# Graph network on 128-node blocks: an equality search 416 edges back instead of 288, one block of extra columns fewer, and block counts by TensorE

## The chip, the cores and the metric

The kernel runs on one core of one Trainium2 chip, as one program with one launch. The metric is the device time of that program in microseconds, the median of several executions. The engines are called TensorE (PE in the profile; PEld is its weight load), VectorE (DVE), ScalarE (ACT), GpSimd (POOL) and SyncE (SP); DVEq, POOLq and SPq are the queues of instructions that aren't arithmetic (DMA issues, register work). [...]

## The reference, cut to what matters

The input is x (6250 nodes x 128), and a list of 106,250 edges (src, dst), sorted by dst, in which each edge stands in both directions and each node has a loop. Five stages gather over these edges:

```
h = x @ lin_w.T
for i in range(3):                        # three layers
    m   = h @ weight[i]
    agg = segment_sum(m[src], dst, N)
    h   = gru_cell(agg, h, ...)
x = layernorm(x + h)
...                                       # hypergraph layer on x[row], x[col]
e    = leaky_relu(s1[src] + s2[dst])      # attention over the neighbours
attn = exp(e - max) / segment_sum(...)
x = layernorm(x + relu(segment_sum(attn * mapped[dst], src)))
edge_new = mlp([x[src], x[dst]])          # a small network on every edge
x = layernorm(x + (x + mlp([x, segment_sum(edge_new, dst)])))
```

## The kernel before

**Matrices in place of gathers.** Sums over neighbours are computed as products with a dense matrix of edge multiplicities. NP = 6656 columns are NBP = 52 blocks of 128: NB = 49 blocks hold the 6250 nodes, and EXT_BLOCKS = 3 more hold "extra" columns. The matrix is written by scattering one cell for each edge: GpSimd sends, column by column, 128 cell values to 128 addresses (L1754, 832 scatters). If the same (src, dst) pair occurs twice, two scatters would fall on one cell, so an edge that has its equal less than a given distance ahead is counted and its value raised by one for each; and since sorting leaves equal pairs apart by at most the length of a node's edge list, a node with more edges than that distance is broken up: every RUN = 289 edges at most one edge moves its node's cells to a column (and row) of the extra blocks. There are at most (E-1)/RUN = 367 of these, and 3 x 128 = 384 columns for them.

**Preparation.** The edges lie as 128 x 832, in SL = 8 slabs of 128 x 104. Each slab is compared with the HALO = RUN - 1 = 288 edges ahead of it. VectorE builds TRIES = 24 comparisons a slab (same_keys, L2504 to L2513): each compares the slab's own 104 keys with SHIFTS = 12 shifted windows of the halo, 1248 columns of 0 or 1, into one of four buffers eq. TensorE adds each up twice, through an identity matrix (same_keys, L2142 to L2151): three products of 416 columns onto a bank that gathers, for each edge, the equals behind it, and twelve products of 104 columns onto another bank at an offset that moves by one column a shift, which gathers the equals ahead (up to SLW + HALO = 392 columns, one bank). These twelve take their offset from a register, since the tries stand in a loop of four tries an iteration (`turns`, which writes the first iteration out and loops over the rest). The columns that reach beyond the slab are the spill (L2612), which products with shifted identity matrices pass to the next partition (the loop over BACK, 3 offsets; GpSimd makes two matrices for an offset, L1681). `halo` fetches the keys of the following partitions in the same way (TensorE L2103, VectorE L2493).

Then follow the slot keys, the first rows h0, and the count of edges in each of VB = 128 virtual blocks: VectorE compares the 832 block numbers of a partition with b, sums the row with the same instruction, b from 0 to 127 (count_block, L2701 to L2712), in a loop of two masks; one product with a vector of ones adds up the partitions (L2210). The sums give the numbers of tiles, addresses and due times (sums_asked, sums_given) and end in `need_ready`, on which SP's queue begins to load matrix tiles.

**Six matrix passes.** A pass computes for GROUPS = 13 groups of GW = 512 columns the product over all NBP = 52 blocks k, in TURNS = 13 turns of KT = 4 tiles, from a ring of four loaded tile buffers. In the first pass (first_pass, first_pe) the order is FIRST_ORDER, 12 groups, then the extra rows of these in turns of their own (blocks 49 to 51; m from 1 to KT), then the last group; SP loads a group's tiles when the scattered units that they need have been written (group_there, L617). In the fm mode (passes 1, 2, 3 and the scaled pass 4; matrix_pe, L862 to L937) every block k is two products of 512 columns, an upper and a lower part. In the group with the extra columns (n = 0) a tile of an extra row has only `cut` = 128 columns (L905). In the att mode (the attention pass) every block is four products of 130 columns (L912). VectorE takes each group out of PSUM (L959), and casts and rest run on ScalarE and VectorE. Beside passes 1 and 2 GpSimd scatters a second table (L1814), and beside the attention pass and behind it, it gathers the rows of the edge network (L1182).

**What sets the order.** Each engine runs its own list in the order of the program, and semaphores couple them: same_ready and same_used (comparison and sums), halo_given, spill_ready, cells_ready (a slab's cells are there, GpSimd may scatter), masked (count), consts (GpSimd's constants, the second release ahead of the first products), tile_landed, tile_used and group_out.

## Time and profile before

| what | us |
| --- | --- |
| runs of the kernel before | 4449.68, 4444.3, 4443.11 |
| their median | 4444.3 |
| the profiled execution | 4449.57 |
| its span | 4447.8 |
| first slab's cells scattered from | 86.6 |
| last spill copy (eighth slab) | 460.9 |
| first tile load of the first pass | 698.5 |
| last group of the first pass taken out | 1217.2 |

Of the span PE is busy 86% (3809.3 us), PEld 71%, DVE 75%, POOL 58% and ACT 52%; the mean granted clock of TensorE is 0.931 of full speed. Busy shares are means over stages that differ much: in the first 700 us the matrix product hasn't begun, and DMA is at rest for most of it. Every row below is read together with the stretch that it comes from. The chain of work that ended last gives 15% to PE, 11% to POOL and 5% to issue; PE's part of it is the attention pass, L913, with 13%.

### The profile page before, as it was taken

The page shows a single profiled execution, that of the slowest core. Times are in us where ns is not written, and L with a number is a line of the kernel's source. Part 1 is how long each engine was busy: PE and PEld are TensorE (multiplying, and loading weights), DVE is VectorE, ACT ScalarE, POOL GpSimd, SP SyncE. Part 2 cuts the span into 40 slices and gives each one's busy share as a digit, 9 for nine tenths or more (in the row PEclk, how much of TensorE's full clock was granted, in tenths as well). Part 3 has the DMA queues.
Part 4 walks back from the last instruction along what each step waited for, and adds up shares of the span by engine and source line. Part 5 has one row for each costly group of instructions (what it writes and reads, how often), then busy time and mean ns, then how long its engine had stood idle before and what let it go on. Part 6 is the DMA issues. An engine that isn't in the chain of part 4 may idle for free. (4 is left out here: it accounts for less than half of the span.)

```text
span 4447.8 us, 85851 instructions
## 1 busy us (share of the span) xinstructions
PE 3809.3 (86%) x24420; PEld 3170.6 (71%) x24481; DVE 3338.7 (75%) x7908; ACT 2332.4 (52%) x3120; POOL 2563.6 (58%) x2609
## 2 busy tenths in 40 slices
PE   5888507998889998999699899969999998888876
PEld 3566306777677776777588678758999997777775
DVE  6887897997888878887876643466888777777766
ACT  0000304665555555554555555558888865666655
POOL 3777777777477777777770000000147777777772
PEclk8899758999999999999899899979999998999988
DMA  9930006999928872886288888604566766777863
GB/s 381 373 119 1 3 0 244 369 369 318 307 66 276 269 234 90 289 274 190 87 294 298 199 278 298 227 1 131 158 205 227 242 200 218 245 231 245 258 211 123
DMA packets 372190, 950.50 MB, mean 214 GB/s; under 512 B 114634, under 2 KB 138300, under 8 KB 365251
## 3 DMA queue, kind: packets, MB, share of 16 engines
q1 hardware_dynamic: 225090, 656.12, 45.0%
q10 hardware_dynamic: 58609, 180.13, 10.7%
q0 software_dynamic: 88208, 110.81, 8.8%
q8 instruction: 136, 2.23, 0.2%
q14 instruction: 147, 1.20, 0.1%
HBM read 704.02 MB, written 242.80 MB: 213 GB/s over the span
## 5 line engine op out<-in xcount | busy, mean ns | idle before, releaser
L1814 POOL DMA_INDIRECT edges_halves<-local,gather_idx x832 | 851.1, 1023 | 299.6 <-issue 253.3
L1754 POOL DMA_INDIRECT adj_t<-cell_val,cell_at x832 | 814.6, 979 | 320.9 <-issue 320.9
L906 PE MATMUL ps<-tiles_r,stage_r 128*128 128x512 f32 x2028 | 809.3, 399 | 41.9 <-ACT tiles_r L837 22.4
L1182 POOL DMA_INDIRECT x_fm<-table,gather_idx x288 | 309.3, 1074 | 818.2 <-DMA table<-cell_at 676.6
L837 ACT CAST tiles_r<-onehot 128x1024 fp32r<-128x1024 f16 x338 | 354.5, 1050 | 298.1 <-DMA onehot<-adj_t 160.0
L906 PEld LDWEIGHTS ps<-tiles_r,stage_r 128*128 128x128 f32 x2028 | 385.0, 190 | 151.3 <-DVE tiles_r L1085 24.7
L740 DVE TENSOR_SCALAR_CACHE_REDUCE big<-ps 128x512 f16<-128x512 f16 (+2 forms) x724 | 429.9, 652 | 73.6 <-PE ps L692 62.1
L913 PE MATMUL ps<-stage,big 128*128 128x130 f32 x4046 | 466.8, 277 | 13.8 <-DVE big L1075 10.9
L913 PEld LDWEIGHTS ps<-stage,big 128*128 128x128 f32 x4046 | 461.5, 193 | 14.5 <-issue 10.6
L793 ACT ACTIVATE big<-big,cols,stage 128x512 f32 (+1 forms) x508 | 371.4, 803 | 64.4 <-PE ps L913 48.9
L908 PE MATMUL ps<-tiles_r,lower_r 128*128 128x512 f32 x1016 | 400.9, 395 | 0.0
L908 PE MATMUL ps<-tiles_r,lower_late 128*128 128x512 f32 x1012 | 398.8, 394 | 0.0
L1279 PE MATMUL ps<-big,stage 128*128 x1920 | 268.3, 298 | 104.5 <-ACT stage L1228 44.2
L1314 DVE TENSOR_TENSOR stage<-ps,big 128x128 f32<-128x128 f32 x960 | 203.4, 283 | 184.5 <-PE ps L1279 103.3
L1279 PEld LDWEIGHTS ps<-big,stage 128*128 128x128 f32 x1920 | 246.4, 208 | 132.2 <-issue 131.8
L2128 PE MATMUL ps<-big,ident_h 128*128 128x104 bf16 (+1 forms) x2880 | 319.3, 248 | 9.3 <-issue 8.6
L1085 DVE CAST tiles_r<-onehot 128x1024 fp32r<-128x1024 f16 x338 | 245.8, 728 | 105.6 <-PE ps L908 92.1
L1182 POOL DMA_INDIRECT big<-table,gather_idx x272 | 261.4, 961 | 87.2 <-issue 81.1
L1182 POOL DMA_INDIRECT stage<-table,gather_idx x272 | 259.1, 953 | 82.9 <-issue 81.1
L2128 PEld LDWEIGHTS ps<-big,ident_h 128*128 128x128 bf16 x2880 | 228.8, 101 | 101.4 <-issue 17.0
L640 ACT CAST tiles_r<-onehot 128x2048 fp32r<-128x2048 f16 (+2 forms) x91 | 162.4, 1790 | 258.7 <-DMA onehot<-adj_t 229.5
L2511 DVE TENSOR_TENSOR big<-ps,stage 128x1248 bf16<-128x1248 f32 x192 | 271.1, 1453 | 27.6 <-PE ps L2128 26.7
(511 smaller groups left out, 8409.4 us busy)
## 6 DMA issues: line engine op xcount, KB each, us to landing
onehot<-adj_t SPq DMA_DIRECT2D x332, 512.0 KB
big<-adj_t SPq DMA_DIRECT2D x332, 512.0 KB
onehot<-adj_s SPq DMA_DIRECT2D x170, 512.0 KB
adj_t<-rows ACTq DMA_DIRECT2D x13, 6656.0 KB
adj_s<-big ACTq DMA_DIRECT2D x157, 512.0 KB
big<-edge_rows SPq DMA_DIRECT2D x120, 512.0 KB
big<-adj_s SPq DMA_DIRECT2D x84, 512.0 KB
x_fm<-adj_s SPq DMA_DIRECT2D x84, 512.0 KB
```

The source lines that it names most:

```text
L740: last = nc.vector.tensor_scalar(turned[turn % RING][:, j, of, :].rearrange("p m c -> p (m c)"), flips[turn % 2][:, j, of, :].rearrange("p ...
L793: nc.scalar.activation(tile32[s][:, m * GW:(m + 1) * GW], r_rows[:, bass.ds(g * GW, GW)], ACT.Relu, bias=col(MINUS_ONE), scale=stage_nm[:, ...
L837: nc.scalar.copy(tile_r[s][:, 0:TW // 2], raw_tile(p, s)[:, 0:TW // 2]).then_inc(S("cast_act"), 1)
L906: nc.tensor.matmul(psum_fm(p, n)[:, 0:cut], upper_rows[:, k, :], tile[:, 0:cut], start=k == 0, stop=False, skip_group_check=True)
L908: last = nc.tensor.matmul(psum_fm(p, n)[:, 0:cut], lower_of(p)[:, k, :], tile[:, 0:cut], start=False, stop=k == NBP - 1, skip_group_check= ...
L913: last = nc.tensor.matmul(psum_nm(p, n, j), tile[:, j * P:(j + 1) * P], stage_nm[:, k, 0:AW], start=k == 0 and j % 2 == 0, stop=k == NBP - ...
L1182: nc.gpsimd.indirect_dma_start(to[:, u * P:(u + 1) * P], None, table[0:N, :], bass.IndirectOffsetOnAxis(gather_idx[:, r:r + 1], 0)).then_i ...
L1279: last = nc.tensor.matmul(spot.q_bank(g)[:, (u % 4) * P:(u % 4 + 1) * P], ring_ohT[:, h * CH + u, :], q_nm[:, bass.ds(blk[u] * P, P)], sta ...
L1754: nc.gpsimd.indirect_dma_start(out, bass.IndirectOffsetOnAxis(cells[:, c:c + 1], 0), cell_val[:, c:c + 1], None).then_inc(S(name), 16)
L1814: nc.gpsimd.indirect_dma_start(edges_halves, bass.IndirectOffsetOnAxis(slot_at[:, at:at + 1], 0), slot_val[:, at:at + 1], None).then_inc(h ...
L2128: return nc.tensor.matmul(ps[:, bank, of], stationary, moving, start=False, stop=True, skip_group_check=True)
L2511: nc.vector.tensor_tensor(eq[done % 4], own_keys(n).unsqueeze(1).to_broadcast([P, SHIFTS, SLW]), bass.AP(behind.tensor, behind.offset, [be ...
```

## The change

1. RUN goes from 289 to 417, so HALO is 416, and an edge is compared with 416 ahead. SHIFTS is 13, TRIES 32, BACK has 4 offsets of 104. (E-1)/RUN is 254 columns, so two extra blocks are enough: LIVE = NBP - 1 = 51 blocks are multiplied in every pass, and in the group with the extra columns 384 columns of a tile in place of 512. The matrix, its layout and its loads stay as they are.
2. KEYS = SLW + HALO = 520 is more than a bank's 512 columns. The OVER = 8 columns beyond go to the other bank, behind its 416. Only in the last iteration can a product reach across, so this is written out (last_one), with such products split in two. The other seven stay in `turns`.
3. A try is four wide products in place of three (416, 416, 416 and 104 columns) and 13 of 104 columns in place of 12. Spill copy and opening of banks follow the new sizes.
4. GpSimd makes two shift matrices for each offset, so eight in place of six, and clears half of the ring's rows (`rows`); carry_row moves into these.
5. Counting: VectorE only compares (no sum), 128 written-out instructions alternately into two bf16 masks. TensorE adds the partitions, for each b two products of 416 columns, with a stationary matrix whose column b is one, onto one bank; at the end VectorE sums the 416 columns.

```diff
-RUN = 289
+RUN = 417
...
-assert (E - 1) // RUN <= NP - EXT
+LIVE = NBP - 1
+assert (E - 1) // RUN <= LIVE * P - EXT
...
-SHIFTS = 12
+SHIFTS = 13
 TRIES = HALO // SHIFTS
+KEYS = SLW + HALO
+BANK = 512
+OVER = max(KEYS - BANK, 0)
...
-        mask_h = [edge_b[2 + s][:, 0:EC // 2].bitcast(F16) for s in range(2)]
+        mask_h = [edge_b[2 + s][:, 0:EC // 2].bitcast(BF16) for s in range(2)]
+        one_column = edge_b[2][:, EC // 2:EC // 2 + P].bitcast(BF16)
...
-                for m in range(1, KT):
-                    last = products(out, turn % RING, NB + m - 1, m, m == 1, m == KT - 1)
+                for m in range(1, 1 + LIVE - NB):
+                    last = products(out, turn % RING, NB + m - 1, m, m == 1, m == LIVE - NB)
...
-            tiles_of(2 * len(FIRST_ORDER), LAST_FROM, 0, NBP)
+            tiles_of(2 * len(FIRST_ORDER), LAST_FROM, 0, LIVE)
...
-                    for m in range(KT):
+                    for m in range(min(KT, LIVE - KT * t)):
...
-                            cut = P if n == 0 and k >= NB else GW
+                            cut = GW if n else P if k >= NB else GW - (NBP - LIVE) * P
...
-                        for j in range(1 if n == 0 and k >= NB else KT):
+                        for j in range(KT if n else 1 if k >= NB else KT - (NBP - LIVE)):
...
-            step(nc.gpsimd.memset(rows[:, :, :], 0.0))
+            step(nc.gpsimd.memset(rows_flat[:, 0:TW // 2], 0.0))
...
                         for m in range(0, SHIFTS, 4):
-                            added(4 + n % 2, slice(0, 4 * SLW), ident_h[:, :], eq[u][:, m:m + 4, :].rearrange("p m c -> p (m c)"))
+                            to = min(m + 4, SHIFTS)
+                            added(4 + n % 2, slice(0, (to - m) * SLW), ident_h[:, :], eq[u][:, m:to, :].rearrange("p m c -> p (m c)"))
                         for m in range(SHIFTS):
-                            last = added(6 + n % 2, bass.ds(SHIFTS * r + m + 1, SLW), ident_h[:, :], eq[u][:, m, :])
+                            over = SHIFTS * r + m + 1 + SLW - BANK if last_one else 0
+                            if over > 0:
+                                added(4 + n % 2, slice(4 * SLW, 4 * SLW + over), ident_h[:, :], eq[u][:, m, SLW - over:SLW])
+                                last = added(6 + n % 2, slice(BANK + over - SLW, BANK), ident_h[:, :], eq[u][:, m, 0:SLW - over])
+                            else:
+                                last = added(6 + n % 2, bass.ds(SHIFTS * r + m + 1, SLW), ident_h[:, :], eq[u][:, m, :])
                         last.then_inc(S("same_used"), 1)
-                turns(pe, TRIES // 4, same_keys)
+                turns(pe, TRIES // 4 - 1, same_keys)
+                same_keys(TRIES // 4 - 1, last_one=True)
...
-            pe.wait_ge(S("sums_asked"), 13)
-            nc.tensor.matmul(ps[:, 2, 0:1], count_b, ones[:, 0:1], start=True, stop=True).then_inc(S("sums_given"), 1)
+            for b in range(VB):
+                pe.wait_ge(S("masked"), b + 1)
+                for j in range(2):
+                    last = nc.tensor.matmul(ps[:, 6, 0:EC // 2], one_column[:, P - 1 - b:2 * P - 1 - b],
+                                            mask_h[b % 2][:, j * (EC // 2):(j + 1) * (EC // 2)], start=b == 0 and j == 0,
+                                            stop=b == VB - 1 and j == 1, skip_group_check=True)
+                last.then_inc(S("counted") if b < VB - 1 else S("sums_given"), 1)
...
-                nc.vector.tensor_copy(spill, ps[:, 6 + n % 2, SLW:KEYS]).then_inc(S("spill_ready"), 1)
+                nc.vector.tensor_copy(spill[:, 0:HALO - OVER], ps[:, 6 + n % 2, SLW:KEYS - OVER])
+                nc.vector.tensor_copy(spill[:, HALO - OVER:HALO], ps[:, 4 + n % 2, 4 * SLW:4 * SLW + OVER]).then_inc(S("spill_ready"), 1)
...
-            def count_block(b):
-                for s in range(2):
-                    wait(dve, S("masked"), 2 * b + s - 1)
-                    nc.vector.tensor_scalar(mask_h[s], blk0_h, iota[:, bass.ds(2 * b + s, 1)], None, ALU.is_equal,
-                                            ALU.add, accum_out=count_b[:, bass.ds(2 * b + s, 1)]
-                                            ).then_inc(S("masked"), 1)
...
+            step(nc.vector.memset(one_column, 0.0))
+            step(nc.vector.memset(one_column[:, P - 1:P], 1.0))
+            for b in range(VB):
+                wait(dve, S("counted"), b - 1)
+                nc.vector.tensor_scalar(mask_h[b % 2], blk0_h, iota[:, b:b + 1], None, ALU.is_equal).then_inc(S("masked"), 1)
...
-            nc.vector.tensor_copy(tiny[:, 1:2], ps[:, 2, 0:1]).then_inc(S("sums_asked"), 1)
+            nc.vector.tensor_reduce(tiny[:, 1:2], ps[:, 6, 0:EC // 2], AX_X, ALU.add).then_inc(S("sums_asked"), 1)
```

## Rows read from the trace of the kernel before

**Rows 1.** Single lines: count, ns min/median/max, first and last start in us.

```profile
L1754 POOL DMA_INDIRECT adj_t<-cell_val,cell_at x832: 963/967/1818, 86.6 to 1167.6; - x167
...
L1814 POOL DMA_INDIRECT edges_halves<-local,gather_idx x832: 963/970/1491, 1220.7 to 2324.2; - x167
...
L2612 DVE COPY big<-ps x8: 457/458/459, 76.2 to 460.9; 128x288 f32<-128x288 f32 x8
```

**Rows 2.** Single lines of the counting and its cast, same columns.

```profile
L2699 DVE CAST big<-acc x1: 595/595/595, 540.0 to 540.0; 128x832 f16<-128x832 int32 x1
...
L2704 DVE TENSOR_SCALAR_CACHE_REDUCE big<-big,iota x128: 1071/1072/1079, 540.9 to 667.9; 128x832 f16<-128x832 f16 x128
```

**Rows 3.** Order of time in the fifth slab: start us, us, group, count.

```profile
267.03 19.26 DVE L2511 TENSOR_TENSOR big<-ps,stage 128x1248 bf16<-128x1248 f32 x14
...
268.87 12.16 PE L2128 MATMUL ps<-big,ident_h 128*128 128x416 bf16 x120
...
288.45 6.82 PE L2128 MATMUL ps<-big,ident_h 128*128 128x416 bf16 x60 [0.28 <-issue]
...
290.27 1.46 DVE L2511 TENSOR_TENSOR big<-ps,stage 128x1248 bf16<-128x1248 f32 x1 [0.59 <-PE ps L2128]
...
310.27 1.46 PE L2128 MATMUL ps<-big,onehot 128*128 128x104 f32 x12
```

**Rows 4.** TensorE's queue at its sums, 100 to 400 us: register operations.

```profile
L2128 PEldq FUSED_REGOPS  x1374: 46/46/79, 122.2 to 400.0; - x197
```

**Rows 5.** Stretches: us, busy time (instructions) of each engine, PEclk, DMA share, GB/s.

```profile
292.55:292.60 0.05, 0.05 (x5) 0.05 (x2) 0.05 (x1) 0.00 (x0) 0.05 (x1) 1.00 0.00 0
...
515.00:536.00 21.00, 17.18 (x83) 9.44 (x82) 14.87 (x42) 19.23 (x56) 15.89 (x17) 1.00 0.02 1
...
541.00:545.00 4.00, 0.00 (x0) 0.00 (x0) 4.00 (x9) 0.00 (x0) 2.93 (x4) 0.50 0.02 0
...
700.00:1050.00 350.00, 345.66 (x2903) 277.20 (x2903) 310.89 (x1025) 232.94 (x129) 266.12 (x276) 0.99 1.00 364
...
1050.00:1070.00 20.00, 9.38 (x62) 7.28 (x60) 7.63 (x31) 4.44 (x4) 15.12 (x17) 0.74 0.50 170
...
1170.00:1180.00 10.00, 7.95 (x52) 6.19 (x53) 7.88 (x28) 5.70 (x4) 2.90 (x3) 0.83 0.79 262
...
1333.00:1338.00 5.00, 5.00 (x23) 3.89 (x21) 0.61 (x2) 2.14 (x3) 3.78 (x5) 1.00 0.98 381
...
2195.00:2223.00 28.00, 21.66 (x82) 14.48 (x82) 27.01 (x66) 22.72 (x38) 21.90 (x21) 1.00 0.67 191
...
3100.00:3440.00 340.00, 340.00 (x3047) 340.00 (x3047) 276.02 (x497) 290.57 (x429) 142.40 (x135) 1.00 0.62 195
```

**Rows 6.** SP's waits, 700 to 1240 us: total us, times, longest.

```profile
SPq L612 <- POOLq L1768: 19.8, 2, 14.4
```

**Rows 7.** Groups taken out of PSUM in passes 1 and 3, columns as above.

```profile
L959 DVE COPY acc<-ps x12: 671/672/692, 1369.6 to 1647.6; 128x512 f32 x8, 128x512 f32<-128x512 f32 x4
...
L959 DVE COPY acc<-ps x6: 691/692/692, 2396.1 to 2515.6; 128x512 f32 x5, 128x512 f32<-128x512 f32 x1
```

**Rows 8.** GpSimd's waits from 3000 us on: total us, times, longest.

```profile
POOL big L1182 <- DMA table<-cell_at: 4.6, 1, 4.6
```

**Rows 9.** Order of time at the start, after the eighth slab, and in attention.

```profile
2.28 1.86 POOL L1686 MEMSET rows<- 128x2112 f32 x1
...
5.32 7.98 POOL L1681 TENSOR_SCALAR_AFFINE_SELECT onehot<-ident 128x128 f32<-128x128 f32 x10 [0.23 <-POOL big L1687]
...
19.11 1.01 PE L2093 MATMUL ps<-ident,big 128*1 128x128 f32 x4 [10.27 <-POOL ext_i L1725]
...
473.37 0.17 DVE L2632 TENSOR_TENSOR ext_i<-ext_f 128x8 int32<-128x8 f32 x1
...
3019.67 5.75 ACT L793 ACTIVATE big<-big,cols,stage 128x512 f32<-128x512 f32 x8 [0.23 <-DVEq L377]
...
3023.47 10.14 PE L913 MATMUL ps<-stage,big 128*128 128x130 f32 x64 [5.96 <-DVE big L1075]
```

More of the change, by code:

```diff
@@ L88 @@
 SLE = P * SLW
-SHIFTS = 12
+SHIFTS = 13
 TRIES = HALO // SHIFTS
+KEYS = SLW + HALO
+BANK = 512
+OVER = max(KEYS - BANK, 0)
 BACK = [min(SLW, HALO - d * SLW) for d in range(-(-HALO // SLW))]
-assert HALO % SHIFTS == 0 and TRIES % 4 == 0 and RUN > SLW and SL * SLE == P * EC
+assert HALO + SLW - SHIFTS <= BANK and 4 * SLW + OVER <= BANK and HALO % SHIFTS == 0 and TRIES % 4 == 0 and RUN > SLW and SL * SLE == P * EC
 ZEROED = [(GROUPS - 1, 0, 1), (2, 3, 4, 5), (6, 7, 8, 9, 10, 11)]
@@ L249, in gnn @@
         mask = edge_b[5][:, 0:EC // 4].bitcast(U8)
-        KEYS = SLW + HALO
         keyx = stage[:, NBP * W - SL * KEYS:NBP * W].rearrange("p (s c) -> p s c", s=SL)
@@ L295, in gnn @@
         tr_w = stage[:, 10 * P:16 * P].rearrange("p (m f) -> p m f", f=P)
-        carry_row = stage[0:1, 16 * P:16 * P + SL * P + 1]
-        carry_in = stage[0:1, 16 * P + SL * P + 1:16 * P + SL * P + 1 + 4 * P]
-        assert 16 * P + SL * P + 1 + 4 * P <= NBP * W - SL * KEYS
+        carry_row = rows[:, :, :].rearrange("p t w -> p (t w)")[0:1, TW // 2:TW // 2 + SL * P + 1]
+        carry_in = stage[0:1, 16 * P:16 * P + 4 * P]
+        assert 16 * P + 4 * P <= NBP * W - SL * KEYS and TW // 2 + SL * P + 1 <= 2 * CH * W
         extra_to, first_dst, extras, extra_base, extra_ends, last_dst = [slab_f[:, k, :] for k in range(6)]
@@ L908, in body @@
                             last = nc.tensor.matmul(psum_fm(p, n)[:, 0:cut], lower_of(p)[:, k, :], tile[:, 0:cut],
-                                                    start=False, stop=k == NBP - 1, skip_group_check=True)
+                                                    start=False, stop=k == LIVE - 1, skip_group_check=True)
                             continue
                         tile = tile32[s][:, m * GW:(m + 1) * GW]
-                        for j in range(1 if n == 0 and k >= NB else KT):
+                        for j in range(KT if n else 1 if k >= NB else KT - (NBP - LIVE)):
                             last = nc.tensor.matmul(psum_nm(p, n, j), tile[:, j * P:(j + 1) * P], stage_nm[:, k, 0:AW],
-                                                    start=k == 0 and j % 2 == 0, stop=k == NBP - 1, skip_group_check=True)
+                                                    start=k == 0 and j % 2 == 0, stop=k == LIVE - 1, skip_group_check=True)
                     last.then_inc(S("tile_used"), 1)
@@ L2137, in _, with same_keys @@
                 pe.wait_ge(S("same_ready"), TRIES * n + 1)
-                opened(4 + n % 2, 4 * SLW)
+                opened(4 + n % 2, 4 * SLW + OVER)
                 if n == 0:
-                    opened(6, KEYS)
-                def same_keys(i, n=n):
+                    opened(6, KEYS - OVER)
+                def same_keys(i, n=n, last_one=False):
                     for u in range(4):
@@ L2155, in _ @@
                 if n < SL - 1:
-                    opened(6 + (n + 1) % 2, KEYS)
+                    opened(6 + (n + 1) % 2, KEYS - OVER)
                 for k, w in enumerate(BACK):
@@ L2699, in _ @@
             step(nc.vector.tensor_copy(blk0_h, t_ai))
-            def count_block(b):
-                for s in range(2):
-                    wait(dve, S("masked"), 2 * b + s - 1)
-                    nc.vector.tensor_scalar(mask_h[s], blk0_h, iota[:, bass.ds(2 * b + s, 1)], None, ALU.is_equal,
-                                            ALU.add, accum_out=count_b[:, bass.ds(2 * b + s, 1)]
-                                            ).then_inc(S("masked"), 1)
-            step(nc.vector.memset(count_b, 0.0))
-            turns(dve, VB // 2, count_block)
-            dve.wait_ge(S("masked"), VB)
+            step(nc.vector.memset(one_column, 0.0))
[3 more added lines that the diff above has]
+                nc.vector.tensor_scalar(mask_h[b % 2], blk0_h, iota[:, b:b + 1], None, ALU.is_equal).then_inc(S("masked"), 1)
             dve.sem_inc(S("sums_asked"), 1)
             dve.wait_ge(S("sums_given"), 13)
-            nc.vector.tensor_copy(tiny[:, 1:2], ps[:, 2, 0:1]).then_inc(S("sums_asked"), 1)
+            nc.vector.tensor_reduce(tiny[:, 1:2], ps[:, 6, 0:EC // 2], AX_X, ALU.add).then_inc(S("sums_asked"), 1)
             dve.wait_ge(S("sums_given"), 14)
```

## The prediction

> **What bounds the kernel now.** I read the page first, then the busy times in stretches, the order of time inside one slab, the waits of SP's queue and of GpSimd, and last the evictions of each matrix pass. The 4447.8 us span has three parts for this change.
>
> Preparation, 0 to 698 us. GpSimd scatters one column every 1.30 us from the moment the first slab of cells is ready (832 from 86.6 us on), but VectorE and TensorE take until 698 us to get to the first matrix pass: eight slabs of equality search to 461 us, then slot keys and h0, then counting from 541 to 669 us [rows 1, 2]. In a slab the pace is TensorE's: in the hardware loop an iteration of four tries takes 7.14 us (it starts every 7.14 us, 0.28 and 6.82 us of 60 products), while VectorE's 14 comparisons in a row took 1.376 us each, 5.5 for four, and VectorE waits for TensorE after them [rows 3]. The products are spaced by their issue and not by their columns: every one with an address from a register has a register operation of 46 ns beside it [rows 4]. The first iteration has none of these: 120 products of two iterations took 12.16 us, less 6.82 for the loop's leaves 5.3, VectorE's pace [rows 3].
>
> The first pass, 698 to 1217 us, is TensorE's too, 99% busy at the full clock, except where SP waited for scattered units, two waits with 19.8 us in all [rows 5, 6]. GpSimd's scatters end at 1168 us [rows 1].
>
> The five later passes: TensorE starts a product of 512 columns every 0.23 us and is the bound in passes 3 and 4 (five groups in 119.5 us, 23.9 each, which is 104 x 0.23) and, with some waits for tiles, in 1 and 2 (eleven groups in 278.0 us, 25.3 each) [rows 7]. In the attention pass it is 100% busy: 3047 rows of the trace in 340 us, two rows to a product, so 0.223 us each [rows 5]. Behind it GpSimd's last gathers set the edge stage, so what the attention pass gains is kept up to GpSimd's own readiness, for which it waits 4.6 us [rows 8].
>
> **The change part by part.** The sum is made in this execution's time, 4449.6 us (span 4447.8), 0.12% over the median of 4444.3; I apply the difference to the median.
>
> 1. *Equality search, 24 tries of 12 shifts to 32 of 13.* A try goes from 15 to 17 products: one own product (register address) and one 104-column product at a fixed address. In the loop a try takes 6.82/4 = 1.705 us. With 12 x 46 ns of register work taken off, 15 products share 1.15 us, 77 ns each [rows 3, 4]. So a loop try grows by 77 + 123 = 0.20 us to 1.905, an iteration to 7.14 + 0.80 = 7.94. Six loop iterations instead of five: 47.6 - 35.7 = +11.9 us. The first iteration goes at VectorE's pace, now 1.376 x 13/12 = 1.49 us a comparison: +0.65. The last iteration is now written out with fixed addresses and eight split products, 76 x 77 ns = 5.9 us by TensorE and 4 x 1.49 = 6.0 by VectorE: I take 5.9. Around the loop: halo copy 128 columns wider, +0.13 (the comparison's rate, 1248 columns in 1.376 us, and no row is slower); spill copy 120 columns wider and a second small copy, +0.25; four more spill products on the path, +0.45 (12 take 1.46 now [rows 3]). Fourth halo pair: hidden behind VectorE's cell operations between slabs (310.27 + 1.46 to the next comparison); without that cover +0.5. Together +19.3 per slab, x 8 = +154. VectorE's comparison of 1.49 us stays under 1.905, so it stays hidden. Bounds: if the added products cost only 44 ns (five of 217 ns in flight at 292.55 us [rows 5]), and the last iteration 5.2 us, 8 x 17 = 136; if they cost 120 ns each and the written-out iteration runs like the loop, 8 x 21.5 = 172.
>
> 2. *Four more shift matrices on GpSimd before its second release, half the fill of the ring rows.* +4 x 0.8 - 0.9 = +2.3 us; ten matrices took 7.98 us, half the fill is 0.9, and TensorE waits for exactly that release until 19.1 us [rows 9], and slab 0 with it.
>
> 3. *Counting by TensorE.* Now 128 in 127.0 us and one more, 128 x 1.00 us [rows 2]. Then: a comparison on VectorE without a running sum, two 416-column products on TensorE, two mask buffers. A buffer's round is comparison + 0.05 + products + 0.03. Products at the full clock: 416 columns at the 0.23 us for 512 [rows 7] make 0.187 each; two, and about 0.2 for weights and the end of the last, 0.58 (estimated). The comparison reads and writes 2 bytes per element, which no row shows; bounds are the 0.17 us of a tiny operation [rows 9] and the 0.595 us of a one-source operation on 832 elements with one 4-byte side [rows 2]; I take the middle, 0.38. Round 1.04, two blocks in flight, 0.52 per block, 66.6 us: -61.6. With 0.595: 80 us, -48. At the least TensorE's own 2 x 0.187: 48 us, -80. At half clock TensorE's part is about 0.95 and a round 1.41: 90 us, -38. The reduction of 416 columns in place of a product and a copy is under 1 us either way.
> [...]
>
> 4. *The first pass takes up some of it.* Preparation ends 154 + 2.3 - 61.6 = 94.7 us later, the scatters only some 21 us later (slab 0). So both waits go: TensorE was idle 10.6 of the 20 us from 1050 on and then at the half clock, and idle 2 of the 10 from 1170 at 0.83 [rows 5]: -16 (12 to 20). In the turns of the extra rows, the block left out saves 12 x 2 products at most, 5.5 us; VectorE's evictions of these turns share that stretch, I count nothing and keep 5 in the range. The last group gives 0.5, which I let go.
> GpSimd asks for the finished eighth slab behind 416 scatters, at 86.6 + 416 x 1.30 = 627 us, then some 648; it was ready at 473.5 [rows 9] and will be at 473.5 + 156 = 630. Just met, and if missed by some us the waits that go leave it slack.
>
> 5. *The third extra block left out of the passes.* Per full group one k less, 2 x 0.23 = 0.46 us, x 12 = 5.5; in passes 3 and 4 whole, in 1 and 2, where tile waits already cost 1.4 us a group, some 3.3. First group: 98 products of 384 instead of 512 columns, 5.6 us of TensorE. Pass 3: VectorE is 27.0 of 28 us busy there and hides it, 0.5. Passes 1 and 2: VectorE has little left in the last 5 us of TensorE's group [rows 5], so about 5 each. Pass 4: 5. Sum 8.3 + 8.3 + 6 + 10.5 = 33. Attention: 12 x 4 x 0.223 = 10.7, and in the first group 49 x 0.223 = 10.9 (ScalarE, at 0.72 a block from 3019.7, needs 35.3 and ends near 3055; TensorE, from 3023.5, needs 49 x 3 x 0.223 = 32.8 and ends near 3056, so it still sets it, just [rows 5, 9]). Of 21.6 GpSimd, whose first gathers start before the pass has ended, can use about 19.5. Total -52.5, bounds -38 and -62.
>
> Sum: 154 + 2.3 - 61.6 - 16 - 52.5 = +26.2, so 4470 us.
>
> GpSimd's second scatter (1220.7 to 2325 us, in step with TensorE's passes 1 and 2 [rows 1]) starts later by as much as the first pass ends later and is needed only by pass 4: slack that the shorter passes do not use up.
>
> **Rivals.** (a) *Preparation is hidden by the scatters.* The place is SP's wait for units: if those, not TensorE, set the end of the first pass, it moves by 21 us only, and 21 - 52.5 gives 4413, faster. It decides if the first pass had more than 75 us of such waits; SP shows 19.8 [rows 6]. 3%.
> (b) *Both searches cheap:* slabs at 136, counting at TensorE's own 48 us, so -80: 136 + 2.3 - 80 - 16 - 52.5 = -10, 4434. For it: dense products at 44 ns in the trace [rows 5]. Against: the loop's spacing. 10%.
> (c) *They cancel.* Slabs at 142, counting at 55 us: +2.8, 4447, within 0.2% (8.9 us, about what this kernel's times can tell from no change). 14%.
> (d) *Counting on a cold TensorE and a slow comparison.* [...] Against: at 515 to 536 us TensorE, busy 17.2 of 21 us with small products between waits, had the full clock [rows 5]. 10%. [...]
> (e) Forecast, slower by 10 to 50 us: 63%.
>
> **Numbers.** Likeliest 4470. Bounds combined (slabs -18/+18, counting -21/+25, first pass -9/+4, passes -10/+14): about 4446 to 4498, which leaves out rivals (a), (b) and (d). Faster 0.13 (a, b), same 0.14 (c), slower 0.73 (d, e). The likeliest case's own range is 4453 to 4494.
>
> **What would show it.** Right: slab loops of 7.9 us an iteration of 68 products; slabs about 19 us longer each, the last spill near 617 us; count about 67 us long; first tile load near 793 us; no wait of SP for GpSimd in the first pass; first pass ended near 1296; groups of 23.46 us in passes 3 and 4; first group of the attention pass 11 us shorter. Wrong: loop iterations near 7.5 (the added products ride along), a count of 45 or of 90 us, a granted clock of a half in it, SP waits for units after 793 us, or passes 1 and 2 keeping 25.5 us a group.

## The result and the profile after

The changed kernel takes 4480.56 us (median of 4 runs), beside 4446.99 us for the kernel before on the same chip: ratio 1.0068, 95% interval 1.0056 to 1.008, so 30 us slower by the ratio and 34 by the medians. The profiled execution has a span of 4479.8 us, 32.0 more than before, and the two spans can be compared milestone by milestone.

| milestone | before, us | after, us | difference | predicted |
| --- | --- | --- | --- | --- |
| TensorE's first use of GpSimd's constants | 19.1 | 20.3 | +1.2 | +2.3 |
| first cells scattered | 86.6 | 105.0 | +18.4 | +21 |
| eighth spill copy | 460.9 | 598.0 | +137.1 | +156 |
| first tile load | 698.5 | 779.2 | +80.7 | +94.7 |
| end of the first pass | 1217.2 | 1287.7 | +70.5 | +79 |
| last group of pass 2 | 2071.2 | 2135.0 | +63.8 | +62 |
| last product of pass 4 | 2871.5 | 2921.1 | +49.6 | +46 |
| last product of the attention pass | 3655.2 | 3684.0 | +28.8 | +24 |
| end | 4447.8 | 4479.8 | +32.0 | +26 |

Single lines of the changed kernel, in the columns of [rows 1, 2]: the scatters, the larger spill copy and the comparisons of the count.

```profile
L1758 POOL DMA_INDIRECT adj_t<-cell_val,cell_at x832: 963/968/1819, 105.0 to 1189.1; - x167
...
L2628 DVE COPY big<-ps x8: 582/583/583, 93.9 to 598.0; 128x408 f32<-128x408 f32 x8
...
L2722 DVE TENSOR_SCALAR big<-big,iota x128: 416/437/653, 678.4 to 749.9; 128x832 bf16<-128x832 f16 x128
```

A slab grew by 17.0 us ((598.0 - 460.9 - 1.2) / 8) and not by 19.3. The count takes 750.3 - 678.4 = 71.9 us; before it took 128.0. The scatters began 18.4 us later and ended 21.5 us later.

A slab of the changed kernel in order of time (start, us, group), TensorE's sums, which answer to [rows 3]:

```profile
300.45 7.38 PE L2132 MATMUL ps<-big,ident_h 128*128 128x416 bf16 x68 [0.28 <-issue]
308.15 7.33 PE L2132 MATMUL ps<-big,ident_h 128*128 128x416 bf16 x68 [0.32 <-issue]
315.79 12.58 PE L2132 MATMUL ps<-big,ident_h 128*128 128x416 bf16 x144 [0.31 <-issue]
...
329.34 1.93 PE L2132 MATMUL ps<-big,onehot 128*128 128x104 f32 x16
```

An iteration in the loop starts every 7.67 us (7.70 and 7.64 here, predicted 7.94); the third row holds one loop iteration of 68 products and the written-out one of 76, and 12.58 less 7.33 and 0.3 leaves 4.95 us for the latter (predicted 5.9). That is less than four comparisons of VectorE (4 x 1.48), since VectorE had been waiting and stood up to four buffers ahead.

The count, as a stretch, and in order of time at 699 us:

```profile
680.00:750.00 70.00, 60.10 (x250) 14.52 (x248) 56.43 (x126) 0.00 (x0) 53.55 (x55) 0.98 0.02 1
```

```profile
698.26 0.88 PE L2223 MATMUL ps<-big 128*128 128x416 bf16 x4 [0.18 <-DVE big L2722]
...
697.76 0.79 DVE L2722 TENSOR_SCALAR big<-big,iota 128x832 bf16<-128x832 f16 x2 [0.28 <-PE ps L2223]
```

The granted clock was 0.98 in it; in the kernel before it was 0.50 at 541 to 545 us, with TensorE idle [rows 5]. In most of it VectorE makes two masks in 0.79 us, waits 0.28 us for TensorE to give one back, and so on: an exchange of two buffers, 0.56 us a block. The comparison took 437 ns: the 380 of the prediction, the middle of its two bounds, came nearer than the 595 of the nearest row of before.

Groups taken out of PSUM in passes 1, 2 and 3, in the columns of [rows 7]; 11 steps lie between the first and the last of 12:

```profile
L963 DVE COPY acc<-ps x12: 671/675/692, 1439.6 to 1715.2; 128x512 f32 x8, 128x512 f32<-128x512 f32 x4
...
L963 DVE COPY acc<-ps x12: 672/677/691, 1860.8 to 2135.0; 128x512 f32 x8, 128x512 f32<-128x512 f32 x4
...
L963 DVE COPY acc<-ps x12: 681/692/693, 2315.9 to 2577.7; 128x512 f32 x8, 128x512 f32<-128x512 f32 x4
```

That is 25.05, 24.93 and 23.80 us a group, after 25.27, 24.95 (1796.8 to 2071.2 in 11 steps) and 23.9. The 0.46 us a group that two products fewer should give arrived neither in pass 2 nor, in this execution, in pass 3. Passes 1 and 2 with the stages between them became 6.7 us shorter (70.5 - 63.8), where 16.6 were predicted. From the end of the first pass to the last group of pass 2 they take 847.3 us, and 854.0 before.

A stretch of pass 2, busy times as in [rows 5]:

```profile
1870.00:2110.00 240.00, 228.24 (x967) 181.29 (x965) 193.36 (x467) 127.90 (x122) 185.75 (x179) 0.99 0.87 280
```

TensorE is idle 11.8 us of it, VectorE 46.6 us. In the same stretch SP's queue waits for VectorE to be done with a loaded tile, and hardly at all for ScalarE, which reads the same tiles (total us, times, longest):

```profile
SPq L149 <- DVE tiles_r L1089: 112.9, 82, 4.8
SPq L149 <- DVE rows_r L1089: 45.8, 27, 8.1
SPq L588 <- ACT tiles_r L841: 0.7, 2, 0.4
```

No wait of SP for GpSimd's units is left in the first pass (19.8 us before, [rows 6]). At the end GpSimd waits 2.3 us for the table where it waited 4.6 [rows 8]:

```profile
POOL big L1186 <- DMA table<-cell_at: 2.3, 1, 2.3
```

### The profile page after: what moved, and what is told of

Read it like the earlier page. It is cut to its first block and busy times, and to the rows that moved or that the text cites. A ratio compares the mean times of both kernels' runs of the same rounds, so it can differ in the third digit from the quotient of the medians.

```text
span 4479.8 us, 89220 instructions
## 1 busy us (share of the span) xinstructions
PE 3949.7 (88%) x26004; PEld 3240.1 (72%) x26005; DVE 3388.2 (76%) x7853; ACT 2332.5 (52%) x3120; POOL 2572.4 (57%) x2613
## 5 line engine op out<-in xcount | busy, mean ns | idle before, releaser
L1818 POOL DMA_INDIRECT edges_halves<-local,gather_idx x832 | 857.7, 1031 | 345.8 <-issue 253.3
L910 PE MATMUL ps<-tiles_r,stage_r 128*128 128x512 f32 (+1 forms) x1989 | 788.9, 397 | 46.9 <-ACT tiles_r L841 24.0
L917 PE MATMUL ps<-stage,big 128*128 128x130 f32 x3898 | 449.1, 276 | 14.7 <-DVE big L1079 11.3
L2132 PE MATMUL ps<-big,ident_h 128*128 128x104 bf16 (+3 forms) x4416 | 444.7, 240 | 12.1 <-issue 10.4
L917 PEld LDWEIGHTS ps<-stage,big 128*128 128x128 f32 x3898 | 443.5, 192 | 15.6 <-issue 11.4
L2527 DVE TENSOR_TENSOR big<-ps,stage 128x1352 bf16<-128x1352 f32 x256 | 392.4, 1563 | 52.4 <-PE ps L2132 51.2
L2132 PEld LDWEIGHTS ps<-big,ident_h 128*128 128x128 bf16 x4416 | 326.4, 100 | 132.2 <-issue 24.7
L912 PE MATMUL ps<-tiles_r,lower_r 128*128 128x512 f32 (+1 forms) x996 | 389.4, 391 | 0.0
L912 PE MATMUL ps<-tiles_r,lower_late 128*128 128x512 f32 (+1 forms) x993 | 387.2, 390 | 0.0
L910 PE MATMUL ps<-rows_r,stage_r 128*128 128x512 f32 (+1 forms) x663 | 263.9, 398 | 27.1 <-DVE rows_r L1089 19.7
```

Of the source, the lines that this page charges most:

```text
L910: nc.tensor.matmul(psum_fm(p, n)[:, 0:cut], upper_rows[:, k, :], tile[:, 0:cut], start=k == 0, stop=False, skip_group_check=True)
L912: last = nc.tensor.matmul(psum_fm(p, n)[:, 0:cut], lower_of(p)[:, k, :], tile[:, 0:cut], start=False, stop=k == LIVE - 1, skip_group_check ...
L917: last = nc.tensor.matmul(psum_nm(p, n, j), tile[:, j * P:(j + 1) * P], stage_nm[:, k, 0:AW], start=k == 0 and j % 2 == 0, stop=k == LIVE ...
L1818: nc.gpsimd.indirect_dma_start(edges_halves, bass.IndirectOffsetOnAxis(slot_at[:, at:at + 1], 0), slot_val[:, at:at + 1], None).then_inc(h ...
L2132: return nc.tensor.matmul(ps[:, bank, of], stationary, moving, start=False, stop=True, skip_group_check=True)
L2527: nc.vector.tensor_tensor(eq[done % 4], own_keys(n).unsqueeze(1).to_broadcast([P, SHIFTS, SLW]), bass.AP(behind.tensor, behind.offset, [be ...
```

## The experiments

Two questions: which part of the change is worth what, and in which company (count_only, live_only, wide_only, after_oldcount); and what holds the slabs and passes 1 and 2 (the others). Times are medians, ratios are against the kernel before on the same chip. Of a diff only the lines that matter are shown.

**count_only: the kernel before with the new count.** The parts of the diff on mask_h, one_column and the count, nothing else:

```diff
+            for b in range(VB):
+                wait(dve, S("counted"), b - 1)
+                nc.vector.tensor_scalar(mask_h[b % 2], blk0_h, iota[:, b:b + 1], None, ALU.is_equal).then_inc(S("masked"), 1)
```

> The kernel before with only the counting changed (VectorE compares, TensorE adds). Theory, waits in series: the count takes about 72 us in place of 128 and the first tile load comes some 56 us earlier, but GpSimd's scatters keep their end near 1168 us and the first pass can end no earlier than some 49 us behind them; SP's waits for scattered units grow from 20 to about 70 us and the time moves by -5 to +3 us. Rival, preparation counts in full whatever the scatters do: -50 to -56 us. Rival, the count itself costs more when it stands on the path alone (TensorE cold): count of 90 us, granted clock a half in it.

4452.24 us, ratio 1.0011 (1.0001 to 1.0021). SP's waits in the first pass, and the scatters:

```profile
SPq L613 <- POOLq L1769: 67.9, 4, 47.4
```

```profile
L1755 POOL DMA_INDIRECT adj_t<-cell_val,cell_at x832: 964/971/1819, 87.5 to 1172.5; - x167
```

The count ended at 613.8 us, 55 us earlier, but the first tile load came at 659.1, 39 us earlier. In between VectorE waits for what GpSimd reads back behind its fourth slab of scatters:

```profile
642.84 0.41 DVE L2752 CAST ext_f<-ext_i 128x3 f32<-128x3 int32 x1 [18.82 <-DMA ext_i<-ext_node]
```

And all that was left became waiting for scattered units, 67.9 us in place of 19.8. The end of the first pass was at 1225.0, 8 us later than before. What is ready sooner isn't sooner done, as the scatters end no sooner: the last one began at 1172.5 us, 4.9 later than before.

**live_only: the kernel before with 51 blocks in all products.** The parts of the diff on tiles_of, cut, j and stop; search and RUN as before, so what the third extra block holds is missing from the sums:

```diff
+LIVE = NBP - 1
...
-                    for m in range(KT):
+                    for m in range(min(KT, LIVE - KT * t)):
```

> The kernel before with only the third extra block left out of all products (the search stays at 288 and its extra columns still need three blocks, so the output lacks what the third block holds). Theory, read from the two traces behind the first pass: -38 us, of it about -4 in passes 1 and 2 each, -14 in passes 3 and 4, -21 in the attention pass, nothing in the first pass. Rival, the terms of the prediction: -52 us, of it -8.3 in each of passes 1 and 2.

4405.31 us, ratio 0.9904 (0.9888 to 0.9921): 43 us. The part is worth that by itself, less than the 52.5 predicted and a little more than the 38 read from the two traces. All of it lies behind the first pass, which ended 2.8 us later than before (1220.0). Its groups step 25.15 us in pass 1 and 24.56 in pass 2 (1371.7 to 1648.4 and 1794.4 to 2064.6, 11 steps each), 23.23 in pass 3.

**wide_only: the changed kernel with LIVE = NBP and the old count**, so the wider search alone. Its other edit is the count's part of the diff, backwards.

```diff
-LIVE = NBP - 1
+LIVE = NBP
```

> The changed search alone (416 back, 32 tries of 13), all three extra blocks multiplied and the old count. Theory: slabs +137 us to the last spill, first tile load +137, first pass shortened by 10 to 16 us because its waits for scatters go, total +121 to +129. Rival, scatters hide preparation: +20 us, the delay of the first slab. Rival, wider search costs the predicted +154 in slabs: total +138.

4574.18 us, ratio 1.0273 (1.0255 to 1.029), +121 to +126 us (by the ratio and by the medians). The first tile load was at 837.9 us, +139.4; the first pass took 505.4 us in place of 518.7. So a longer preparation gets 13 us of waits back and pays the rest in full.

**after_oldcount: the changed kernel with the old count.** The lines of count_only, backwards.

> The changed kernel with the old counting (VectorE sums by itself). Theory, worth depends on what waits: in the changed kernel SP never waits for scattered units, so the count's 56 us stand on the path alone, +52 to +58 us against the changed kernel (4532 to 4538 us), where the same edit moved the kernel before by about nothing. Rival, the count is worth little in any order: under +20 us.

4535.2 us, ratio 1.0183 (1.0166 to 1.02), against 1.0068 for the changed kernel: 55 us by the medians (4535.2 - 4480.6), 51 by the ratios. The same edit is worth 51 to 55 us here and nothing, or some 4 us the wrong way, in the kernel before. From wide_only this kernel differs by the block alone, which is worth 39 us between them (40 by the ratios). So the three parts add up in this order: 126 for the search, less 39 and 55, is 32 us.

**after_static: the written-out search.**

```diff
-                turns(pe, TRIES // 4 - 1, same_keys)
+                for i in range(TRIES // 4 - 1):
+                    same_keys(i)
```

> The changed kernel with all eight iterations of four tries written out on TensorE, so that no product takes its offset from a register. Theory, the loop's spacing is issue (77 ns a product and 46 ns for a register): an iteration falls from 7.68 us to VectorE's own pace, 6.0 to 6.3 us, a slab by 9 to 10 us, the last spill copy from 598 to about 520 us; the scatters then become the bound of the first pass, SP waits for units again, and the time falls by 49 to 59 us against the changed kernel, which is 10 to 25 us below the kernel before. Rival, products are spaced by their columns or by VectorE already: slabs as before within 1 us each, time unchanged. Rival, more instructions to load cost as much as the registers: slabs faster by under 3 us each.

4419.66 us, ratio 0.9933 (0.9916 to 0.9949): 61 us below the changed kernel and 29 below the kernel before, a little more than expected. One slab's comparisons in order of time, then the spill copies and SP's waits:

```profile
298.46 32.49 DVE L2528 TENSOR_TENSOR big<-ps,stage 128x1352 bf16<-128x1352 f32 x22
```

```profile
L2629 DVE COPY big<-ps x8: 582/583/583, 87.2 to 519.0; 128x408 f32<-128x408 f32 x8
```

```profile
SPq L616 <- POOLq L1772: 31.6, 2, 25.7
```

Comparisons run without a gap, 32.49 / 22 = 1.477 us each, where in the loop a try took 7.67 / 4 = 1.92. The edit takes away the addresses from a register and the loop's own turn at once. The idle time where an iteration begins is about 0.3 us of 7.67 (the rows of the slab above), so the turn can't be most of the 1.8 us that an iteration lost. VectorE is now the pace, a slab is 9.9 us shorter ((598.0 - 519.0) / 8), and the scatters are the bound of the first pass again: its first load is 78.7 us earlier, its end 57.2 (1230.5).

**before_static: the same edit in the kernel before.**

> The kernel before with its six iterations of four tries written out. Theory: slabs fall to VectorE's pace of 1.38 us a comparison in place of 1.785, by 8 us each for the five loop iterations, 64 us in all, but the first pass is then held by the scatters, which gain only what the first slab gives, 7 to 8 us: the time falls by 0 to 9 us. Rival, preparation counts in full: -50 to -64 us.

4448.57 us, ratio 1.0 (0.9989 to 1.001). The last spill copy was at 392.6 us, 68.3 earlier, the end of the first pass at 1211.6, 5.6 earlier. The rest is in SP's waits and nothing of it in the time:

```profile
SPq L612 <- POOLq L1768: 69.2, 4, 50.3
```

**no_fourth: a try without its fourth wide product.**

```diff
-                        for m in range(0, SHIFTS, 4):
+                        for m in range(0, SHIFTS - 1, 4):
```

> The changed kernel without the fourth wide product of a try, the one of 104 columns at a fixed address (the thirteenth shift's equals are then missing from one of the two sums). It prices that product in the loop: the prediction took 77 ns for it and 123 ns for the one with an address from a register, so an iteration would fall from 7.68 to 7.37 us. Rival, the fixed-address product rides along in the time in which register work holds the queue: 7.68 to 7.55 us, and the added register product alone costs about 100 ns.

4482.77 us in one run. Two iterations in the loop:

```profile
306.06 7.35 PE L2132 MATMUL ps<-big,ident_h 128*128 128x416 bf16 x64 [0.28 <-issue]
313.68 12.26 PE L2132 MATMUL ps<-big,ident_h 128*128 128x416 bf16 x136 [0.28 <-issue]
```

An iteration starts every 7.62 us (313.68 - 306.06) in place of 7.64 to 7.70. The last spill copy came at 593.3 us in place of 598.0, 4.7 us over 256 tries. So the fixed-address product of 104 columns costs under 20 ns a try, and the rival held. Nearly all of the 0.13 us by which a try grew (7.67 / 4 - 7.14 / 4) is then the one product with an address from a register, for which the prediction took 0.123.

**scatter2_late: GpSimd's second scatter begins when pass 1 is over.**

```diff
             pool.wait_ge(stage_end, ended["first"])
+            pool.wait_ge(S("group_out"), 38)
```

> The changed kernel with GpSimd's second scatter started only when pass 1 is over, so that pass 1 runs without scatters beside it and passes 2 and 3 with them. Theory, the scatters beside a pass hold back its tiles: groups of pass 1 fall from 25.05 to about 23.5 us, pass 2 stays near 25, pass 3 rises from 23.7 to about 25, and pass 4 may wait for the late scatter (the whole is slower, by up to some 200 us). Rival, passes 1 and 2 are slow for another reason (their own loads and casts): pass 1 stays at 25 us a group and pass 3 at 23.5 to 23.8.

4686.61 us in one run; the scatter now ran from 1704.8 to 2806.8 us and the scaled pass waited for it. Groups of passes 1, 2 and 3:

```profile
L963 DVE COPY acc<-ps x12: 680/684/691, 1437.6 to 1703.3; 128x512 f32 x8, 128x512 f32<-128x512 f32 x4
...
L963 DVE COPY acc<-ps x12: 671/678/692, 1848.3 to 2124.6; 128x512 f32 x8, 128x512 f32<-128x512 f32 x4
...
L963 DVE COPY acc<-ps x12: 671/678/692, 2306.3 to 2562.6; 128x512 f32 x8, 128x512 f32<-128x512 f32 x4
```

24.15, 25.12 and 23.30 us. The theory fell as it stood: without scatters pass 1 got better by 0.9 us of the 1.6 by which it is over TensorE's pace (25.05 to 23.45), and pass 3 with scatters beside it got no worse. In these passes they counted only where something else was nearly late already.

**static_trim: the quarter of the last tile that no product reads is neither loaded nor cast** (on after_static).

```diff
+                        w = TW - GW if t == TURNS - 1 and MODES[p] == "fm" else TW
+                        sp.dma_start(raw_tile(p, s)[:, 0:w], tiles[bass.ds(g * P, P), t * TW:t * TW + w]
...
+                        w = TW - GW if t == TURNS - 1 else TW
+                        nc.vector.tensor_copy(tile_r[s][:, TW // 2:w], raw_tile(p, s)[:, TW // 2:w]
```

> The changed kernel with the written-out search and, besides, in passes 1 to 4 the last turn of a group neither loads nor casts the quarter of its tile that belongs to the block left out. Theory, passes 1 and 2 are held by the supply of tiles (loads beside GpSimd's scatters) and not by TensorE, which is why the block left out gave 3 to 4 us there in place of 8.3: with 1/52 less to load a group falls by up to 0.48 us, 8 to 12 us in all against the written-out version alone. Rival, casts or the chain of semaphores set the pace there: 0 to -3 us. Passes 3 and 4 are TensorE's and stay.

4419.88 us, ratio 0.9928 (0.9911 to 0.9944), the same as after_static. Its pass 2 steps 24.9 us (1799.9 to 2074.0). A quarter of one tile in 13 less to load and cast gives nothing that shows; the rival was right.

**weigh_8: VectorE's weighing on 8 columns.** In passes 1 to 3 VectorE not only casts its half of a loaded tile but also weighs blocks of it: it multiplies a block by a row of 512 weights and sums up (`WEIGHED` names the blocks; 1.5 a turn in passes 1 and 2, one a turn in pass 3). In this run the sums cover 8 columns of a group only, and the rest of each sum is left out.

```diff
-                        nc.vector.scalar_tensor_tensor(out, raw_tile(p, (first_turn + t) % RING)[:, m * GW:(m + 1) * GW],
-                                                       1.0, weights_of[n % 2], ALU.mult, ALU.mult,
+                        nc.vector.scalar_tensor_tensor(out[:, 0:8], raw_tile(p, (first_turn + t) % RING)[:, m * GW:m * GW + 8],
+                                                       1.0, weights_of[n % 2][:, 0:8], ALU.mult, ALU.mult,
```

> The changed kernel in which VectorE's weighing instructions of passes 1 to 3 (scalar_tensor_tensor with a sum, one for each block of the matrix) work on 8 columns in place of 512, so that the weight sums are of 8 columns only. Theory: passes 1 and 2 are held by VectorE, which frees a loaded tile only behind its weighing and cast (three instructions of 0.68 us and a cast of 0.73 us in two turns of 1.9 us each), so the block left out gave nothing there; without the weighing a group falls from 25.05 and 24.9 us to 23.4 to 23.6 us in both. Rival, loads beside GpSimd's scatters: 24.2 us or more in both. Rival, the broadcast load of weights once a group holds the queue: 24.5 or more here, 23.5 with that load cut.

4429.84 us in one run, some 50 us below the changed kernel. Passes 1 and 2:

```profile
L963 DVE COPY acc<-ps x12: 677/692/692, 1433.3 to 1691.3; 128x512 f32 x8, 128x512 f32<-128x512 f32 x4
...
L963 DVE COPY acc<-ps x12: 677/692/692, 1832.7 to 2093.2; 128x512 f32 x8, 128x512 f32<-128x512 f32 x4
```

23.45 and 23.68 us a group, with all loads, casts and scatters as they were. 23.45 is 102 x 0.23: TensorE's pace with 51 blocks. And ScalarE, which waited for landings before (109.4 of 240 us in the stretch of pass 2 shown above), now mostly waits for TensorE (1840 to 2080 us):

```profile
ACT tiles_r L841 <- PE ps L912: 53.5, 75, 0.8
```

**weigh_8_load_8: and the load of the weights on 8 columns.** In the changed kernel this load stands at 1948.34 us in SP's queue, and a tile behind it is late by 3 us, which looked like a cause:

```profile
1955.34 0.69 DVE L1065 SCALAR_TENSOR_TENSOR big<-onehot,big 128x512 f32<-128x512 f16 x1 [3.01 <-DMA onehot<-adj_t]
```

> As weigh_8, and SP's load of the weights, once a group and broadcast to 128 partitions, brings 8 columns in place of 512 (the weight sums are of 8 columns only). In the changed kernel ScalarE waits 2.9 us for a tile behind that load at 1949 to 1955 us. Theory (VectorE's weighing): nothing more than in weigh_8, 23.4 to 23.6 us a group. Rival (that load): this one alone comes to 23.5, weigh_8 not.

4428.91 us in one run; pass 1 steps 23.46 us, pass 2 23.49. The load costs nothing that the weighing didn't already cost.

**static_weigh_moved: one weighing of every second turn goes from pass 2 to pass 3** (on after_static).

```diff
-        WEIGHED = {1: ((0, 3), (0,)), 2: ((1,), (1, 3)), 3: ((2,), (2,))}
+        WEIGHED = {1: ((0, 3), (0,)), 2: ((1,), (1,)), 3: ((2,), (2, 3))}
```

> The changed kernel with the written-out search and one of the weighing instructions (the fourth block of every odd turn) moved from pass 2 to pass 3, where GpSimd's scatters have ended. Theory: pass 2 falls from 25.1 to about 23.5 us a group, pass 3 rises from 23.45 to at most 24.2 (what 1.5 weighings a turn cost pass 1 without scatters beside it), so 8 to 18 us less than the written-out version alone, about 4405 us. Rival, pass 3 loses as much as pass 2 gains: 4415 to 4422 us, as the written-out version.

4415.28 us, ratio 0.9929 (0.9914 to 0.9944). Passes 2 and 3:

```profile
L963 DVE COPY acc<-ps x12: 670/691/692, 1794.6 to 2052.3; 128x512 f32 x8, 128x512 f32<-128x512 f32 x4
...
L963 DVE COPY acc<-ps x12: 674/680/691, 2239.7 to 2505.5; 128x512 f32 x8, 128x512 f32<-128x512 f32 x4
```

Pass 2 fell to 23.43 us a group and pass 3 rose to 24.16, both as expected from half a weighing a turn less or more. Of the 23.5 us won at the end of pass 2 (2075.8 to 2052.3) 7.6 were given back until the first group of pass 3 was taken out, and 9.9 more in the rest of pass 3, so 6.0 were left at its end (2511.5 to 2505.5). As a time it can't be told from after_static, so for the total the rival held. Together with static_trim these two are the fastest versions that compute the whole result here, 0.7% below the kernel before; live_only is faster, but leaves a part of it out.

## Why the prediction was right, and where its terms were off

The prediction said 4470 us, 26 more than before; 30 to 34 more were measured, inside the range, and its sign and main mechanism hold: the wider search costs more than count and block give. That the total came so near is partly luck, as errors cancel. By the milestones slabs and constants cost 19 us less than predicted, while the count, the first pass and the later passes gave some 25 us less. The stated range, 4446 to 4498, is also narrower than its terms make it: their bounds, taken together as the root of the sum of squares, give about 4439 to 4504.

**The slabs, +154 predicted, +136 measured.** The view that the loop is spaced by issue was right: writing it out took a try from 1.92 to 1.48 us, VectorE's pace. The step that failed is "one 104-column product at a fixed address, 77 ns". 77 ns was a mean over three wide and twelve narrow products; no_fourth shows under 20 ns for this one, beside products that have register work of 46 ns with them [rows 4]. With the increment of 0.13 us a try instead of 0.20, six loop iterations give 1.6 us less a slab, and the written-out iteration is another 1.0 shorter (65 ns a product, 4.95 us): 19.3 - 2.6 = 16.7, measured 17.0. That is the low bound of the term, 136 us, reached to the microsecond.

**GpSimd's constants, +2.3 predicted, +1.2 measured.** A small term, with the right sign.

**The count, -61.6 predicted, -56.1 measured** (128.0 to 71.9). A block took 0.56 us in place of 0.52; 0.03 of the 0.04 is half of what the comparison took more, 437 ns and not 380. Of the round's terms, the 0.2 us for weights and the end of the last product and the 0.05 and 0.03 us of the handovers were the author's estimates and stand in no row; what the run shows is TensorE busy 60.10 us with 250 products, 0.48 us a block, in the 0.56 us of the exchange. Rival (d), a count at the half clock with a comparison of 0.595 us, is refuted by the granted clock of 0.98 and the 437 ns. That this edit is worth anything at all rests on the wider search: alone it moved the time by +0.1%, in company it gives 51 to 55 us.

**The first pass, -16 predicted, -10.2 measured** (518.7 to 508.5), -13.3 in wide_only. SP's waits went, as said, but less came of it than the 12 to 20 us predicted from TensorE's idle time; where the rest lies was not looked into. Kernels with the same first pass differ by up to 4 us (505.3 in scatter2_late, 509.4 in no_fourth). Within that, leaving the block out of the turns of the extra rows gives nothing, as counted: after_oldcount took 508.7 us with 51 blocks, wide_only 505.4 with 52.

**Passes 1 and 2, -16.6 predicted, -6.7 measured: the real miss.** The step was "in 1 and 2, where tile waits already cost 1.4 us a group, some 3.3" and 5 more for each first group. The waits for tiles weren't a cost beside TensorE's products but a bound in place of them. SP loads a tile into a buffer only when VectorE has done one or two weighings and a cast on the tile before it, and at 1.5 weighings a turn with the scatters beside it this sets about 25 us a group, whether TensorE has 104 or 102 products: over ten kernels with these weighings and scatters, passes 1 and 2 step 24.7 to 25.3 and 24.6 to 25.2 us, and neither count of blocks is clearly the faster. Nor do the 6.7 us stand out: that stretch is 844.6 us in count_only, with 52 blocks, and 851.7 in no_fourth, with 51. weigh_8 shows the weighing to be the cause: 23.45 and 23.68. That it acts by way of tiles freed late is read from the waits: in the stretch of pass 2 SP waits 158.7 of 240 us for VectorE, and ScalarE 109.4 us for tiles to land, of which 29.0 are left in weigh_8. SP's own waits alone would not tell, as they are 134.9 us in weigh_8 too. VectorE was busy 193.4 of 240 us in the changed kernel's stretch, which is why its share doesn't give it away. A quarter of a tile less (static_trim) and the weights' own load (weigh_8_load_8) change nothing. GpSimd's scatters are 0.9 of the 1.6 us in pass 1, but only together with the weighing, as four cases show (us a group):

| weighings a turn | scatters beside the pass | no scatters |
| --- | --- | --- |
| 1.5 | 25.05 (changed kernel, pass 1) | 24.15 (scatter2_late, pass 1), 24.16 (static_weigh_moved, pass 3) |
| 1 | 23.30 (scatter2_late, pass 3), 23.43 (static_weigh_moved, pass 2) | 23.41 (after_static, pass 3) |

**Passes 3 and 4, -16.5 predicted, -14.2 measured.** The last product of pass 4 is 14.2 us nearer than the last group of pass 2 (63.8 to 49.6). The attention pass then begins 1.6 us later than that, a difference that has arisen before its first instruction on ScalarE (3070.88 us, 51.2 after 3019.67), in the stage ahead of it. In this execution pass 3 kept 23.80 us a group; live_only, after_static and weigh_8 show 23.2 to 23.5 for it. No tile was late: from 2320 to 2560 us TensorE was busy all 240 us at a granted clock of 1.00, with 1031 products in it, where after_static has 1045 from 2260 to 2500. So the products themselves were spaced wider. Why they were, here and in weigh_8_load_8 (23.8, 1030 products), was not settled.

**The attention pass and GpSimd, -21.6 and a loss of 2 predicted, -22.4 and a loss of 3.2 measured** (51.2 to 28.8, then 32.0 at the end). Right within a microsecond or so. In live_only and between wide_only and after_oldcount the block is worth 43 and 39 us as a whole, against the 52.5 of the prediction.

Rival (a) is refuted for the changed kernel, with no wait for scatters in it. Yet in the kernel before it is nearly true: 20 us of such waits looked small, and still every earlier end of the preparation was lost: in count_only the count ended 55 us earlier and the first tile load came 39 earlier, in before_static the last spill copy came 68 us earlier and the load 50, and neither changed the time. What had to be seen is the 49.6 us between the start of the last scatter (1167.6) and the end of the first pass. It is 49.5 in after_static, 49.6 in before_static and 52.5 in count_only, kernels that wait for scatters too: this is about what the pass needs behind the last unit, so in the kernel before it stood at its floor already, and a shorter preparation could give nothing. In the changed kernel it is 98.6 us, and preparation counts. The rival's condition, more than 75 us of such waits, fits a preparation that ends 95 us later; for one that ends earlier the waits that were there are enough.

## What to carry to other kernels

Where two engines race to one meeting point, price a change by who is late there now and who would be late after it: the same count was worth nothing in one kernel and 51 to 55 us in the other. A wait for tiles that recurs in each group may be a bound and not an added cost, and then taking products away behind it gives nothing; look for the last reader that frees the buffer, even if its engine is only 80% busy. And write out short products whose address comes from a register where they set the pace: this alone turned a loss of 0.7% into a gain of 0.7%.

## What the runs showed of the hardware

In the changed kernel a product of a try on TensorE (14 of 104 columns and three of 416) started every 1.92 / 17 = 113 ns on average in the loop, with register work of 46 ns beside most of them, as in [rows 4], and every 65 ns in the written-out iteration (4.95 us for 76). A fixed-address one of 104 columns among them cost under 20 ns (4.7 us over 256 tries in no_fourth). VectorE's comparison of 832 elements with 2-byte input and output took 437 ns in the changed kernel, and 1072 ns in the kernel before with a sum in the same instruction [rows 2]: 635 ns more, so the sum cost more than the comparison. GpSimd's scatters beside a matrix pass cost it 0.9 us a group where VectorE was late with freeing tiles (25.05 against 24.15), and nothing that shows where it wasn't (23.30 and 23.43 against 23.41). And TensorE's products of 512 columns, with the granted clock at 1.00, filled 240 us of pass 3 with 1045 in after_static (from 2260 us on, busy 240.00 us), with 1044 in live_only (from 2260 us on, busy 239.98 us) and with 1031 in the changed kernel (from 2320 us on, busy 240.00 us).
